# A four-block network with routed experts on one core: the first weight of each chunk streamed from DRAM instead of copied in SBUF

**Trace summary.** How to read it: one execution, slowest core, us unless ns; L and a number is a source line. 1 busy time by engine, 2 the same in 40 slices (tenths; PEclk the granted TensorE clock), 3 DMA queues, 4 the chain that set the end, 5 groups by cost and what they waited for, 6 DMA issues and landing times.

```text
span 1967.3 us, 22984 instructions
## 1 busy us (share of the span) xinstructions
PE 1460.1 (74%) x7296; PEld 1096.7 (56%) x7297; DVE 1016.4 (52%) x1730; ACT 594.9 (30%) x1147; POOL 341.9 (17%) x390
## 2 busy tenths in 40 slices
PE   3877565999995688756677765489639995785884
PEld 1444465999994355524333432379638992454872
DVE  4333334222224644635999999456463435546442
ACT  2333321333233354334434342311221112131222
POOL 0000002222220100000000000057404540003770
PEclk8978657999996779976887887789869996886997
DMA  8000060111102000032333332612442212201334
GB/s 306 1 0 0 0 214 25 36 37 38 35 30 96 0 0 0 1 128 78 107 107 108 107 108 75 214 64 91 139 171 67 69 64 94 59 32 54 101 100 136
DMA packets 91635, 152.22 MB, mean 77 GB/s; under 512 B 22893, under 2 KB 70702, under 8 KB 90414
## 3 DMA queue, kind: packets, MB, share of 16 engines
q1 hardware_dynamic: 74254, 107.66, 16.5%
q0 software_dynamic: 15744, 43.01, 6.7%
q10 hardware_dynamic: 1568, 0.71, 0.1%
HBM read 116.45 MB, written 34.90 MB: 77 GB/s over the span
## 4 chain that ended last, share of the span: by engine, by line
PE 52%; DVE 21%; DVEq 7%; ACT 6%; DMA 4%; issue 4%; POOL 3%; SPq 1%; ACTq 1%; POOLq 0%
PE PS L876 16%; PE PS L891 12%; DVE W L2163 7%; DVEq L2161 4%; PE PS L484 3%; PE PS L1326 2%; PE PS L525 2%; PE PS L863 2%; DMA W<-rows_y 1%; DVE W L2157 1%; POOL rows_y L794 1%; PE PS L212 1%; POOL S L790 1%; DMA S<-rows_x,SOURCE 1%; PE PS L889 1%
## 5 line engine op out<-in xcount | busy, mean ns | idle before, releaser
L790 POOL DMA_INDIRECT S<-rows_x,SOURCE x164 | 171.2, 1044 | 1199.2 <-DVE SOURCE L1054 1137.4
L876 PE MATMUL PS<-S 128*128 128x128 f32 x2872 | 359.6, 280 | 7.6 <-DVE S L1059 5.2
L876 PEld LDWEIGHTS PS<-S 128*128 128x128 f32 x2872 | 349.2, 196 | 19.1 <-DVE S L1059 8.8
L891 PE MATMUL PS<-W,S 128*128 x1092 | 254.4, 379 | 0.0
L2054 PE MATMUL PS<-W,WS 128*128 128x512 f32 x256 | 164.3, 801 | 94.3 <-DVE W L2166 94.3
L794 POOL DMA_INDIRECT rows_y<-S,TARGET x164 | 162.0, 988 | 305.4 <-DVE S L1079 201.3
L891 PEld LDWEIGHTS PS<-W,S 128*128 128x128 f32 x1092 | 198.7, 190 | 22.6 <-issue 0.3
L1059 DVE COPY S<-PS 128x256 f32<-128x256 f32 x164 | 69.6, 424 | 260.7 <-PE PS L863 260.7
L2054 PEld LDWEIGHTS PS<-W,WS 128*128 128x128 f32 x256 | 63.3, 260 | 187.4 <-DVE W L2166 111.9
L1065 DVE COPY S<-W 128x1024 f32 (+2 forms) x164 | 124.6, 760 | 75.9 <-issue 75.8
L1167 ACT ACTIVATE S<-PS 128x512 f32<-128x512 f32 (+1 forms) x125 | 66.3, 530 | 298.6 <-PE PS L876 298.6
(11 more groups left out here) (410 smaller groups left out, 1974.0 us busy)
## 6 DMA issues: line engine op xcount, KB each, us to landing
W<-in_w SPq DMA_DIRECT2D x2, 8192.0 KB, 24.8
W<-rows_y SPq DMA_DIRECT2D x32, 512.0 KB, 7.4
W<-in_w SPq DMA_DIRECT2D x4, 4096.0 KB, 12.8
W<-rows_bc SPq DMA_DIRECT2D x32, 512.0 KB, 4.9
WS<-rows_bc SPq DMA_DIRECT2D x32, 512.0 KB, 4.1
rows_x<-S SPq DMA_DIRECT2D x16, 512.0 KB, 6.8
W<-in_w SPq DMA_DIRECT2D x2, 2048.0 KB, 18.2
S<-rows_x,SOURCE POOLq DMA_INDIRECT x164
```

Of the source, the lines that this page charges most:

```text
L790: pool.indirect_dma_start(xc[j % DEPTH], None, k.dram["rows_x"], bass.IndirectOffsetOnAxis(k.SOURCE[:, j:j + 1], 0)).then_inc(xc_loaded[j ...
L876: mm = nc.tensor.matmul(up_block(s, f), up_w[q % ahead_w][:, ct, at_w * P:(at_w + 1) * P], xct[:, ct, :], start=memory or ct == 0, stop=me ...
L891: mm = nc.tensor.matmul(out[:, 0:CH], ht[hidden_at][:, f, :], w2[:, bass.ds(e, 1), f, :], start=f == 0, stop=f == inner - 1)
```

**Timings so far.**

| what | value |
|---|---|
| median of 3 executions | 1968.69 us (1967.57 to 1969.83) |
| the profiled execution: its time, its span | 1969.14 us, 1967.3 us |
| PE, DVE, ACT, POOL busy | 1460.1, 1016.4, 594.9, 341.9 us |
| copy of first weights, L1065, all four expert layers | 124.6 us in 164 copies |
| of it in layer 7 | 44 copies of about 0.43 us listed in its loop |
| layer 4: last VectorE step of the index table | ends at 1286.16 us |
| layer 4: first gather issued, first turning, first up product | 1286.44, 1289.43, 1290.60 us |
| bytes moved by transfers | 152.22 MB, mean 77 GB/s |

**Reference program.**

```python
def _L2_conv_ref(hidden_states, gate_w, w1, w2, w3):          # layer 4: 8 experts, hidden 256 + 256
    ...
    combine = jnp.sum(jax.nn.one_hot(sel, E, dtype=x.dtype) * rw[..., None], axis=1)
    for e in range(E):
        h = jax.nn.gelu(x @ w1[e].T, approximate=False) * (x @ w3[e].T)
        out = out + combine[:, e:e + 1] * (h @ w2[e].T)
    ...
def _L2_ffn_ref(hidden_states, router_w, w1, w2):             # layer 5: 8 experts, hidden 512
    ...
    h = jax.nn.silu(jnp.einsum('td,edf->etf', flat, w1))
    y = jnp.einsum('etf,efd->etd', h, w2)
    out = jnp.einsum('etd,te->td', y, cw)
    ...
def _L3_ffn_ref(x, w_router, w_mh, w_mg, k_ffwd, v_ffwd):     # layer 7: 16 experts, keys and values by head
    ...
    scores = jnp.einsum('htd,hesd->htes', q, k_ffwd)
    act = jax.nn.gelu(scores, approximate=False)
    y_all = jnp.einsum('htes,hesd->hted', act, v_ffwd)
    ...
x = x + _L2_conv_ref(_ln_c(x), ...)                           # layer 4
t = t + _L2_ffn_ref(_ln_t(t), ...)                            # layer 5
x = x + _L3_conv_ref(_ln_c(x), ...)                           # layer 6
t = t + _L3_ffn_ref(_ln_t(t), ...)                            # layer 7
```

**Change tried.** In layers 4, 5 and 7 the first weight is no longer loaded whole into W. SyncE reads the expert's number of each chunk into a register and moves that expert's first weight from DRAM straight into `up_w`: 128 partitions x 2 runs of 2 KB, 512 KB, in layers 4 and 5; 128 x 2 runs of 1 KB, 256 KB, in layer 7. There are still two buffers; the transfer of chunk j is issued once the up products of chunk j - 2 are done, and TensorE waits for its landing. VectorE's copy and its reading of the number are gone there. The first two transfers of a layer are issued after the index table is ready. Layer 1 is as before.

```diff
--- before.py
+++ after.py
@@ -672,6 +672,7 @@
     memory = layer == 7
     inner = {1: 8, 4: 2, 5: 4, 7: 4}[layer]
     width = 256 if memory else hidden
+    streamed = layer != 1
     blocks = 4 if memory else hidden // P
     behind = 1 if layer == 1 else 2
     ahead_w = 1 if layer == 1 else 2
@@ -735,10 +736,13 @@
     rows_stored = Count(k, "rows_stored", UNITS * 16)
 
     act_done = Count(k, "act_done", chunks if layer == 4 else 0)
-    xct_psum, xct_ready, w_ready, up_done, ht_ready, down_done, y_ready = (
-        Count(k, name, chunks) for name in ("xct_psum", "xct_ready", "w_ready", "up_done", "ht_ready", "down_done", "y_ready"))
+    xct_psum, xct_ready, up_done, ht_ready, down_done, y_ready = (
+        Count(k, name, chunks) for name in ("xct_psum", "xct_ready", "up_done", "ht_ready", "down_done", "y_ready"))
     uses = [len(range(q, chunks, DEPTH)) for q in range(DEPTH)]
     xc_loaded, y_stored = ([Count(k, f"{name}{q}", uses[q] * 16) for q in range(DEPTH)] for name in ("xc_loaded", "y_stored"))
+    w_ready = None if streamed else Count(k, "w_ready", chunks)
+    w_loaded = [Count(k, f"results_loaded{q}", len(range(q, chunks, 2)) * 16) for q in range(2)] if streamed else None
+    w_source = k.dram[f"w1_{layer}"].rearrange("(t p) (e f) -> p t e f", p=P, f=width)
     turns = (chunks - DEPTH) // DEPTH
     last_steps = range(turns * DEPTH + 2, chunks + behind)
 
@@ -748,6 +752,8 @@
 
 
     def load_first(sp):
+        if streamed:
+            return
         sp.dma_start(w1.rearrange("p t e f -> p t (e f)"), tiled(k.dram[f"w1_{layer}"])).then_inc(loaded, 16)
 
     def load_second(sp):
@@ -768,6 +774,14 @@
         for u in range(UNITS):
             sp.wait_ge(rows_ready.sem, rows_ready(u + 1))
             sp.dma_start(tiled(k.dram["rows_x"][u * UNIT:(u + 1) * UNIT, :]), rows[:, u * TT:(u + 1) * TT, :]).then_inc(rows_stored.sem, 16)
+        if streamed:
+            sp.wait_ge(table_ready.sem, table_ready(1))
+            sp.wait_ge(rows_stored.sem, rows_stored(UNITS * 16))
+            for j in range(chunks):
+                e = sp.value_load(k.EXPERT[0:1, j:j + 1], min_val=0, max_val=n - 1)
+                if j >= 2:
+                    sp.wait_ge(up_done.sem, up_done(j - 1))
+                sp.dma_start(up_w[j % 2], w_source[:, :, bass.ds(e, 1), :].rearrange("p t a f -> p t (a f)")).then_inc(w_loaded[j % 2].sem, 16)
         for q, stored in enumerate(y_stored):
             sp.wait_ge(stored.sem, stored(uses[q] * 16))
         for u in range(UNITS):
@@ -851,7 +865,7 @@
         mm.then_inc(tokens_psum.sem, 1)
 
 
-        pe.wait_ge(loaded, 2 * 16)
+        pe.wait_ge(loaded, 16 if streamed else 2 * 16)
         pe.wait_ge(table_ready.sem, table_ready(1))
 
         def expert(j):
@@ -867,7 +881,10 @@
             s = q % 2
             if at < chunks:
                 pe.wait_ge(xct_ready.sem, xct_ready(j + 1))
-                pe.wait_ge(w_ready.sem, w_ready(j + 1))
+                if streamed:
+                    pe.wait_ge(w_loaded[q % 2].sem, w_loaded[q % 2]((j - q % 2) * 8 + 16))
+                else:
+                    pe.wait_ge(w_ready.sem, w_ready(j + 1))
                 if at >= 2:
                     pe.wait_ge(ht_ready.sem, ht_ready(j - 1))
                 for f in range(blocks):
@@ -1083,16 +1100,16 @@
         def step(j, q, at):
             if at + 1 < chunks:
                 copy_in(j + 1)
-            if at + ahead_w < chunks:
+            if not streamed and at + ahead_w < chunks:
                 bring_weights(j + ahead_w, (q + ahead_w) % DEPTH, False)
             if layer == 4 and at < chunks:
                 gate_hidden(j, q)
             if at >= behind:
                 copy_out(j - behind, (q - behind) % DEPTH, at < DEPTH + behind)
 
-        dve.wait_ge(loaded, 2 * 16)
-        for j in range(ahead_w):
-            bring_weights(j, j, True)
+        dve.wait_ge(loaded, 16 if streamed else 2 * 16)
+        if not streamed:
+            bring_weights(0, 0, True)
         copy_in(0)
         for j in range(DEPTH + 2):
             step(j, j % DEPTH, j)
```

**Estimate beforehand.** TensorE was taken as full in layers 4 and 5, GpSimd as pacing layer 7, with a new transfer turn binding layer 4. Terms +30, +4, +3 and -2 summed to +35: 2004 us, 1974 to 2044 holding it 8 times in 10.

**After the run.** The kernel now needs 1.4% more time.

The changed kernel took 1997.04 us (median; 1986.53 to 2003.91) against 1968.77 us: 1.0138 times the time before, 95% interval 1.0105 to 1.0171. Repeated beside 19 more executions of the kernel before it was 1.0105 times, 1.0055 to 1.0156. The profiled execution took 2002.64 us, with a span of 2001.0 us.

A forecast was written before the change was run, and what follows sets the result against it.

The forecast's parts named there:

- VectorE's copy was worth nothing: Loops of layers 4 and 5: the copy, 0.69 us a chunk, ends no wait; removing it gives next to nothing.
- a turn of transfer and up products would bind in layer 4: Layer 4's loop: a two-chunk turn takes 5.3 + 1.95 = 7.25 us, 0.76 more a chunk, times 39, +30 us.
- layers 5 and 7 would mostly fit: Loops of layers 5 and 7: transfers mostly land within the slack of 5.5 and about 4.1 us; +4 us together.
- The slack before TensorE waits: Time a transfer has: 3.8 us in layer 4 (2 x 2.87 - 1.95), 5.5 in layer 5, about 4.1 in layer 7.
- paced by GpSimd's gathers and scatters: Layer 7's loop: TensorE busy 44.10 us, the pace set by gathers and scatters, which stay.
- the transfer would take 5.2 us: First-weight transfers of 512 KB: 4.1 and 4.9 us before, estimated 5.2 beside gathers, scatters and the next weight transfer.
- the signals would cost 0.1 us: Layer 4's turn: 0.1 us for signals on top of the 5.2 us transfer, giving 5.3.
- the up products 1.95: Layer 4's turn: up products of a chunk take 1.95 us, as in the kernel before.
- A further loss of clock through the stalls: Layer 4: should stalls also lower TensorE's clock, the time would be above the forecast; no size given.
- The entries: Each loop's entry: the first transfer lands about 1 us later than the first up products began; +3 us.
- What is given back: First-weight loads no longer stand ahead of the stores of rows; this gives back 2 us.

**Why the forecast came near the measured time, and what was mis-sized in it.**

**What the measured slowdown is.** The main cause is layer 4's loop of 39 chunks, which grew from 112.8 to 128.5 us. With two buffers, the transfer of a chunk's first weight is issued only when the up products of two chunks earlier are done, so two chunks take at least one landing plus one set of up products: 4.0 + 2.05 us, about 0.2 from the last product to the issue and 0.1 from the landing to the first product, 6.4 us, 3.2 a chunk, where the chunk's own work was 2.87. The mean chunk took 3.26 us from the fourth chunk on: 24 of 35 took more than 3.0 us, up to 4.6, and the others 2.94 to 2.97. In the chain of waits the transfers hold 66.6% of a stretch of 13 us in which the turn binds nearly always and 25.3% of the loop from its second chunk on; in the kernel before no transfer is in that chain. With four buffers and nothing else but their place changed, the loop took 115.7 us and the kernel 1973.75 us, beside 1989.43 with two buffers and 1970.86 before, although each transfer then took 4.5 us. With only layer 4 streaming its loop still took 128.1 us; with only layers 5 and 7 streaming the kernel took 1972.25 us, no different from before.

**That VectorE's copy was worth nothing: right.** The copy of 0.69 us a chunk ran while TensorE multiplied and ended no wait. VectorE's busy time fell from 1016.4 to 945.6 us. Layer 5 shows it purest: its loop took 143.9 us with the copies, 144.4 us without, and 143.9 us without and with four buffers.

**That a turn of transfer and up products would bind in layer 4, and that layers 5 and 7 would mostly fit: right for layers 4 and 5, near the edge in layer 7.** The slack before TensorE waits was worked out as 3.8 us in layer 4, 5.5 in layer 5 and 4.1 in layer 7; the transfers landed in 4.0, 3.8 and 3.3 us (medians). Layer 5's loop grew by 0.5 us and layer 7's by 1.0, 1.5 us together where 4 had been forecast. Layer 7 was said to be paced by GpSimd's gathers and scatters, which stay. In the kernel before they held 41.7% of the chain of its loop. After the change their line there is 1.7%, with the gathers' landings 7.5%, and the weight transfers hold 27.0%: the landings, up to 4.2 us, ended 13 waits of TensorE, 5.5 us in all. So the new turn took over a large part of the pacing in layer 7 and happened to be hardly longer than the old path. With only layers 5 and 7 streaming its loop took 123.0 us, and with four buffers, where no such wait is left, 119.1.

**That the transfer would take 5.2 us: the step that was mis-sized.** Transfers of the same 512 KB had taken 4.1 and 4.9 us in the kernel before, and 5.2 was reached by adding contention with gathers, scatters and the neighbouring weight transfer. But those transfers had not run alone, as the forecast took it. Most of them were issued in pairs less than 0.5 us apart, so a neighbour's 512 KB was already in their times. That counting it twice is what made 5.2 too large is likely, but was not measured by itself. One of the pairs:

```profile
1173.54 0.32 SPq L1964 DMA_DIRECT2D WS<-rows_bc  x1
1173.90 0.43 SPq L1961 DMA_DIRECT2D W<-rows_bc  x1
```

Measured was a median of 4.0 us in layer 4 (3.5 to 5.5). With 5.2 a chunk would take 3.63 us and the loop 30 us more. A chunk took 3.26 in the mean, and the loop 15.7 us more.

**That the signals would cost 0.1 us, and the up products 1.95: too small, the other way.** From the last up product to the issue that waits for it the trace of the changed kernel has 0.18 us in every turn, from a landing to the first product about 0.1, and up products that start after a wait take 2.05. With the measured 4.0 us but the forecast's own 0.1 and 1.95 a turn would take 6.05 us, a chunk 3.03, and the loop only 6 us more. The turn as it was measured, 6.4 us, gives 12 us, the mean chunk of 3.26 us about 14. So part of the error in the landing was made up by an error of the opposite sign, which is luck.

**How the landing grows with the load.** The median was 3.8 us in layer 5, 4.0 in layer 4, and 4.5 with four buffers in layer 4, where the DMA engines were busy 0.85 of the time. The Trainium skill, DMA: Bandwidth & Descriptors, section "Anatomy of one DMA — SWDGE (gpsimd) path", fits GpSimd's transfers by a fixed 2.0 us plus the bytes at 436 GB/s. For 512 KB that is an estimate of 3.2 us; SyncE's took 3.8 to 4.5 us here, so the measurement decides, and an estimate by that fit would have put layer 4 inside its slack of 3.8 us.

**Part of the loop's 15.7 us was not in the forecast at all.** The second chunk's up products took 3.78 us where they had taken 2.05, because TensorE's granted clock was 0.51 of full speed while they ran, its lower level of 1.2 GHz, where the kernel before was granted 1.00. That is 1.7 us, and it stays with four buffers (the same 3.78 us), which is most of the 2.9 us that their loop still took above before. The up products of the second chunk in the kernel before, and in the changed one:

```profile
1295.33 2.05 PE L876 MATMUL PS<-S 128*128 128x128 f32 x16 [0.52 <-DVE S L1059]
```

```profile
1310.93 3.78 PE L893 MATMUL PS<-S 128*128 128x128 f32 x16 [0.52 <-DVE S L1076]
```

In both, TensorE had idled before the loop and had just done one chunk at 1.2 GHz (3.78 us for its up products). The later rise doesn't come from streaming in this layer. With only layers 5 and 7 streaming, so that layer 4 ran as before, its second chunk took 3.78 us as well, and with only layer 4 streaming it took 2.05 us, while the loop still took 128.1 us. What sets the moment isn't settled. So about 14 of the 15.7 us are waits for transfers. A further loss of clock through the stalls, which had been named as a risk, did not come: the granted clock was 1.00 from 1330 to 1430 us, in the middle of that loop.

**The entries: the size right, the path not.** The forecast was 3 us, because the first weight would land later than the first up products had begun. The loops did begin 1.1, 1.8 and 0.7 us later after their tables, 3.6 together. But TensorE waited there for the first gather of rows, which the change leaves alone. From the gather's issue to the first turning product it took 2.99, 3.00 and 2.88 us in layers 4, 5 and 7 before, and 4.03, 4.71 and 3.53 us beside the first weight transfers. That is nearly the whole delay, and it comes with the streaming: layer 4's entry took 5.4 us with only layer 4 streaming and 4.5 with only layers 5 and 7. In layer 4 the first weight had landed 0.2 us before the up products began. In layer 4, before and after:

```profile
1286.44 1.14 POOL L790 DMA_INDIRECT S<-rows_x,SOURCE  x1 [623.05 <-DVE SOURCE L1054]
1289.43 0.66 PE L863 MATMUL PS<-WS,S 128*128 128x128 f32 x2 [6.10 <-DMA S<-rows_x,SOURCE]
```

```profile
1300.92 1.04 POOL L804 DMA_INDIRECT S<-rows_x,SOURCE  x1 [621.43 <-DVE SOURCE L1071]
1304.95 0.66 PE L877 MATMUL PS<-WS,S 128*128 128x128 f32 x2 [7.16 <-DMA S<-rows_x,SOURCE]
```

**What is given back: right.** Layer 4's table came 1.7 us sooner; 2 had been forecast, from the first-weight loads that no longer stand ahead of the stores of rows. In the kernel before VectorE waited 1.7 us for the stores of layer 4, and the load ahead of them was layer 5's. With only layer 4 streaming the wait was still there; with only layers 5 and 7 streaming it was gone.

**Why the sum came near all the same.** Forecast were +35 us (2004), measured +28 in the first comparison (1997). The forecast was 14 us too high in layer 4's loop. In the one execution of the first measurement that was profiled, the stretch in front of layer 1's table, which the change does not touch, took 16.0 us more, at a lower granted clock. Of the three others (2003.91, 1991.43 and 1986.53 us) only the total is known. Beside 19 executions of the kernel before, the changed kernel's excess was 1989.43 - 1970.86 = 18.6 us, and the stages in layers 4, 5 and 7 of the traces give the same size (15.7 + 3.6 + 1.5 - 1.7 = 19.1 us). So the direction and the mechanism in layer 4 were right, and the change itself costs about 19 us and not 35. That the first median came close to the forecast is partly luck: part of what it measured lay ahead of the change.

**What to carry to other kernels.**

When an on-chip copy is replaced by a transfer, ask what the transfer waits for, not how many bytes it has: with n buffers, n chunks take at least one landing plus the work that frees the buffer, so compare n x (time of a chunk) - (that work) - (issue and signals) with the landing time. Where these are close, the small terms decide: in layer 4 the slack was not 3.8 us but 2 x 2.87 - 2.05 - 0.3 = 3.4, and 4.0 us of landing cost about 14 us over 39 chunks. In layer 5 about 5.1 us against 3.8 cost nothing. Two more buffers, in space that the change itself had freed, took the cost away. The Trainium skill, DMA: Bandwidth & Descriptors, section "Rules for kernel authors", says to issue a transfer early and wait for it late; two buffers do that only where the slack is longer than the landing, as these two layers show. And a copy on an engine that ends no wait is worth nothing, however many microseconds of it the profile lists.

**What was not expected of the hardware.**

- The same program differed by 14.7 us in a stretch ahead of anything that was changed: layer 1's table was ready at 329.1 us in one execution and at 314.4 in another, with mean granted clocks of 0.66 and 0.80 at 150 to 200 us. What sets the clock's course there is open. The 19 executions of the kernel before spread over 22.5 us (1963.06 to 1985.61) where its first four had kept within 2.3 us. A difference of 1% needs the stages of the traces beside the medians.
- Transfers of 512 KB landed in 3.8 us with the DMA engines 0.65 busy, in 4.0 us with 0.74 and in 4.5 us with 0.85 (medians, the longest 7.9 us): from the lightest to the heaviest of these loads the median grew by 0.7 us.
- GpSimd's gathers feel the transfers too: the first gather of a layer fed TensorE 0.7 to 1.7 us later when two first-weight transfers were issued just behind it.
